# Parts of 320 and 128 columns instead of two halves in the second octet's second products

**Trace summary.** The page is one execution under the profiler, slowest core; times in us unless marked ns, Lnnn a source line. Parts: engine busy times, 40 slices in busy tenths (PEclk is TensorE's granted clock), DMA queues, the critical chain, the costliest instruction groups (busy, mean ns, idle before and its releaser), DMA issues.

```text
span 2645.1 us, 56690 instructions
## 1 busy us (share of the span) xinstructions
PE 2563.8 (97%) x21632; PEld 2169.4 (82%) x21632; DVE 2068.2 (78%) x3090; ACT 1509.5 (57%) x2558; POOL 832.4 (31%) x698
## 2 busy tenths in 40 slices
PE   8999799997999879999999999999999999999999
PEld 7999789997999768888788787787787887877877
DVE  5554677686555788888888888888888888888886
ACT  4444432213666556666666666666666666666665
POOL 0000264560000044334343343343333433433431
PEclk9999899998999989999999999999999999999999
DMA  6555100001556577777778877778777778787773
GB/s 239 181 180 194 36 1 1 1 1 52 186 191 239 199 213 210 224 218 210 226 211 218 228 211 216 215 209 229 217 211 224 214 209 224 209 215 215 208 214 107
DMA packets 276250, 476.58 MB, mean 180 GB/s; under 512 B 28584, under 2 KB 258984, under 8 KB 275880
## 3 DMA queue, kind: packets, MB, share of 16 engines
q1 hardware_dynamic: 261672, 447.63, 57.0%
q10 hardware_dynamic: 14336, 25.72, 4.2%
HBM read 319.09 MB, written 102.76 MB: 159 GB/s over the span
## 4 chain that ended last, share of the span: by engine, by line
PE 55%; DMA 3%; DVE 2%; SPq 2%; ACT 2%; issue 1%; ACTq 0%; DVEq 0%
PE d_bank L1105 44%; PE d_bank L1535 11%; DMA y<-y_spill 3%; DVE y L1395 1%; SPq L1184 1%; ACT y L1286 1%; SPq L1131 1%; ACT d_v L1285 1%; DVE d_y_res L1363 0%; ACTq L1131 0%; ACT y L1303 0%; DVE y L1339 0%; SPq L1201 0%; SPq L1165 0%; DVE d_stack L1354 0%
## 5 line engine op out<-in xcount | busy, mean ns | idle before, releaser
L1105 PE MATMUL d_bank<-d_v,d_w_hi 128*128 128x416 f32 (+5 forms) x5600 | 1177.5, 362 | 24.8 <-DVE d_v L1346 19.5
L1303 ACT ACTIVATE y<-d_bank,par 128x448 f32<-128x448 f32 (+1 forms) x1120 | 593.6, 596 | 526.6 <-PE d_bank L1105 520.0
L1105 PEld LDWEIGHTS d_bank<-d_v,d_w_hi 128*128 128x128 f32 (+2 forms) x5600 | 754.9, 187 | 134.0 <-issue 101.3
L1259 POOL CAST d_v<-d_v 64x896 fp32r<-64x896 f32 x448 | 520.8, 1163 | 993.7 <-ACT y L1286 963.7
L1105 PE MATMUL d_bank<-d_v,d_w_lo 128*128 128x416 f32 (+8 forms) x2800 | 711.9, 347 | 0.0
L1395 DVE TENSOR_SCALAR y<-d_bank,par 128x448 f32<-128x448 f32 x784 | 503.7, 678 | 119.6 <-PE d_bank L1105 117.6
L1105 PEld LDWEIGHTS d_bank<-d_v,d_w_lo 128*128 128x128 f32 (+2 forms) x2800 | 386.2, 187 | 10.3
L1535 PE MATMUL d_bank<-y,d_w_out 128*32 128x224 f32 x7168 | 371.7, 355 | 8.2 <-DVE y L1395 3.0
L1535 PEld LDWEIGHTS d_bank<-y,d_w_out 128*32 128x32 f32 x7168 | 209.5, 109 | 162.8 <-ACT y L1303 72.1
L1339 DVE SCALAR_TENSOR_TENSOR y<-y,coef 128x448 f32<-128x448 f32 x336 | 282.5, 867 | 30.4 <-DMA y<-y_spill 29.9
L1346 DVE TENSOR_TENSOR d_v<-y,d_v 128x448 fp32r<-128x448 f32 x336 | 206.9, 647 | 45.2 <-ACT y L1286 44.8
(11 more groups left out here) (125 smaller groups left out, 3100.9 us busy)
## 6 DMA issues: line engine op xcount, KB each, us to landing
y<-x_dram SPq DMA_DIRECT2D x84, 672.0 KB, 7.2
y<-y_spill SPq DMA_DIRECT2D x84, 672.0 KB, 9.6
y_spill<-c_y SPq DMA_DIRECT2D x28, 1792.0 KB, 6.3
d_x_res<-xr_dram SPq DMA_DIRECT2D x112, 448.0 KB, 6.6
out_dram<-d_res SPq DMA_DIRECT2D x224, 224.0 KB, 2.8
a_x<-x_dram SPq DMA_DIRECT2D x26, 1792.0 KB, 7.0
d_blocks<-y SPq DMA_DIRECT2D x444, 56.0 KB, 2.9
d_blocks<-y ACTq DMA_DIRECT2D x444, 56.0 KB, 2.8
```

Of the source, the lines that this page charges most:

```text
L1105: return nc.tensor.matmul(place_in(to, rows, cols), w, source, **flags)
L1259: nc.gpsimd.tensor_copy(two_rows_of_tiles(ring[half], WT, 2, r), two_rows_of_tiles(ring[half], tile, 2, r)).then_inc(mix_done, 1)
L1303: nc.scalar.activation(h[:, n % HB, cols], hid(k % OCT)[:, cols], ACT.Relu, bias=pv("hid_b")[:, k:k + 1]).then_inc(h_act, 1)
```

**Timings so far.**

| What | Value |
|---|---|
| time, median of 3 runs (lowest, highest) | 2646.01 us (2638.68, 2651.45) |
| profiled execution, its own time | 2647.08 us |
| span of the profiled execution | 2645.1 us, granted clock 0.99 |
| TensorE matmuls busy | 2563.8 us, 97% |
| weight loads busy (overlap the matmuls) | 2169.4 us, 82% |
| VectorE busy | 2068.2 us, 78% |
| ScalarE busy | 1509.5 us, 57% |
| second products (L1535) | 7168 matmuls, 371.7 us busy; 7168 weight loads, 209.5 us busy |
| combinations (L1376) | 448, 180.4 us busy, mean 444 ns, 34.5 us idle before them |

**Computes.**

```python
# layer 0: out = relu(x + softplus(scale) * bn(conv1x1(relu(bn(conv3x3(relu(bn(conv1x1(x)))))))))
# layer 1, 64 models of 16 channels, hidden size 128:
perception = concat([x] + eight shifted copies of x, axis=1)    # 9 * 16 rows per model
hdn = relu(einsum('bmchw,mdc->bmdhw', per_g, w1) + b1)          # 144 -> 128
dx = einsum('bmdhw,mcd->bmchw', hdn, w2) + b2                   # 128 -> 16
return x + dx
```

**Change tried.** The second octet's columns are split at 320 instead of at 224, in the second products (their source and the used part of the bank) and in the combinations. The first octet keeps its halves. The number of instructions and the total of columns stay as they are.

```diff
+LAST = 8 * NB
...
         def acc(o, half):
 
-            return banks[2 * o + half][:, 0:ROW]
+            cols = columns(half, o)
+            return banks[2 * o + half][:, 0:cols.stop - cols.start]
...
-        def columns(half):
-            return slice(half * ROW, half * ROW + ROW)
+        def columns(half, o=0):
+
+            split = COLS - LAST if o else ROW
+            return slice(split, COLS) if half else slice(0, split)
...
-                    nc.vector.scalar_tensor_tensor(res[:, o, columns(half)], acc(o, half), pv("out_b")[:, c:c + 1],
-                                                   x_res[:, step % 2, o, columns(half)], op0=ALU.add, op1=ALU.add)\
+                    nc.vector.scalar_tensor_tensor(res[:, o, columns(half, o)], acc(o, half), pv("out_b")[:, c:c + 1],
+                                                   x_res[:, step % 2, o, columns(half, o)], op0=ALU.add, op1=ALU.add)\
...
-                                           h[:, o * OCT + ORDER.index(j), columns(half)], start=not two, stop=two)
+                                           h[:, o * OCT + ORDER.index(j), columns(half, o)], start=not two, stop=two)
```

**Estimate beforehand.** TensorE was taken to set the last stage's pace, pausing only where it needs accumulator banks back, with the combination just on the path. 2646 us plus 19 (18 of delay, 1 or 2 of weight loads) gave 2665 us, range 2655 to 2672.

**Effect.** The kernel needs nearly the same time, 0.45% more.

The kernel with parts of 320 and 128 columns took 2655.63 us (median of 11 runs, 2649.56 to 2669.22), against 2645.16 us (11 runs, 2638.68 to 2653.07) for the kernel before. The ratio is 1.0045, with a 95% interval of 1.0033 to 1.0058. That is slower by 12 us as the ratio has it, with 9 to 15 us as the interval, and by 10.5 us between the medians. The profiled execution has a span of 2653.6 us, granted clock 0.988.

What follows compares the result with a forecast made beforehand.

Steps and rivals of the forecast that it cites:

- The first sum 0.16 us later: Second products, last stage: 96 more columns in the first part's closing set, at 1.7 ns each, delay its sum 0.16 us.
- Both combinations together as long as before: VectorE, second octet: 320 and then 128 columns take 0.47 and 0.34 us, again 0.81 us together.
- The delay reaches the next step's products whole: Stack products after the last combination: they come 0.16 us later in each step, 18 us over 111 steps.
- small hole: TensorE around the stack products: an earlier combination end gives back at most 0.1 us, the next set taking 0.31 against 0.2.
- Exposed weight loads, 1 or 2 us: TensorE's 128-column sets of second products: slightly exposed weight loads may add 1 or 2 us to the time.
- 18 us at the wait are 18 us in the time: TensorE's wait for the last combination: 0.16 us a step over 111 steps adds its whole 18 us to the kernel.
- slower by over 0.5%: Whole kernel's time: chance 0.78, against 0.17 for within 0.5% and 0.05 for faster by over 0.5%.
- The way to a faster kernel that the prediction named: Last combination: being short, it ends 0.1 us sooner after the last product, the hole closes, 2634 us; faster by over 0.5%: 0.05.

**Why the prediction was right in its mechanism and too high in its size.**

**The main cause.** The first products of the next step must wait until VectorE has read the last accumulator bank. With 96 columns more in the first part, its sum is complete 0.16 us later; VectorE stands idle meanwhile (0.52 us ahead of the two combinations instead of 0.36 us) and then needs the same 0.81 us for both parts. So the wait of TensorE's weight loads for these readouts, the combinations, rose from 23.9 to 41.5 us over 111 steps, and the kernel from 2645.16 to 2655.63 us. With other TensorE work put ahead of that wait in both kernels, the wait was gone and so was the difference: 2669.41 us with halves and 2666.12 us with 320 and 128. With the same two sizes in the other order, 128 first, the kernel took 2642.99 us, as before the change (ratio 1.0003, 0.9990 to 1.0015), so neither the sizes nor the number of forms cost anything that the time shows.

**The first sum 0.16 us later: right.** It had been sized as 96 columns of 1.7 ns, from the length of the phase of second products. The trace shows 0.159 us, and a split at 288 gave 0.108 us for 64 columns.

**Both combinations together as long as before: right.** 320 columns take 551 ns and 128 columns 342 ns, overlapped to 0.81 us, as for two times 224.

**The delay reaches the next step's products whole: right.** The stack products begin 0.159 us later after the first rest product; over 111 steps that is 17.6 us, where 18 were predicted. The prediction also saw a small hole of at most 0.1 us a step that an earlier end could give back; no run here brought the end forward, so its worth is open.

**Exposed weight loads, 1 or 2 us: wrong.** No row stood behind this term. The phase from the first second product to the first rest product is 3.182 us before and 3.181 us after, and 3.183 us with 128 and 320. The short parts cost TensorE nothing.

**18 us at the wait are 18 us in the time: wrong.** This is the step that made the sum too high. TensorE was taken to be held only where it needs the accumulator banks back. The time of the whole kernel grew by 10.5 us by the medians and by 12 us by the ratio, with 9 to 15 us as the interval. In the traces the last stage grew by 13.7 us: 17.6 us at the wait, less 3.4 us in the phase of the second products, where TensorE also waits for evictions in some steps, less some 0.4 us elsewhere. Some of these waits come from late loads of the input window: that phase was over 0.3 us longer than its usual 3.182 us in 14 steps before the change and in 12 after it. With the loads of the residual inputs cut to 16 columns, which leaves the residual wrong but takes DMA traffic away, it was so in no step, the sum of what it took over 3.182 us fell to 3.6 us, and the same change of split then made the last stage 17.0 us longer. So a delay at the wait reaches the stage nearly whole where these other waits are absent.

That the delay itself made them shrink from 13.0 to 9.6 us is not shown. Each figure is of one trace; the same sum was 14.3 us with a split at 288 columns and 16.8 us with 128 and then 320 columns, and VectorE's waits for the input window were 29.2 us before and 29.1 us after. Whether the few microseconds between 12 and 13.7 are more than scatter stays open too: the stages ahead of the last, unchanged, end anywhere within 12 us in the traces.

**The forecast of slower by over 0.5% as the likeliest case: missed.** The increase is 0.45%, and its interval lies on both sides of 0.5%. The measured time lies 0.6 us inside the low end of the range, 2655. With 13.7 us in place of 18 and no weight loads the sum gives 2660 us, still 4 us above the median that was measured.

**The way to a faster kernel that the prediction named** was a short last combination that ends sooner after the last product. The last combination did shrink, from 0.44 to 0.34 us, but it starts 0.26 us later, as VectorE comes to it only after 320 columns. (A gain of 0.1 us in 111 steps from 2646 us would have been 2635 us, and not the 2634 us that were put down.)

The Trainium skill, TensorEngine Tiling (Array Packing), PSUM Bottleneck, warns that tiling speeds up TensorE but not the reading of PSUM, and that the reading can then become the limit. The trace agrees for the last two banks of a step: they are finished 0.38 us apart, VectorE needs 0.37 us for one combination of 224 columns, and TensorE's weight loads wait for it in 111 steps.

**What to carry to other kernels.**

When a sum is read out in two parts and a wait stands behind the last, there are two chains: first sum ready plus both readouts, and last sum ready plus the last readout. Making the last part smaller helps only the second chain and lengthens the first by the columns moved, times the producer's time per column; find out which is longer by looking at whether the reader sits idle ahead of the first part or ahead of the last.

A delay at one wait of the busiest engine need not reach the end whole: here 17.6 us at the wait went with 13.7 us in the stage, and with 17.0 us where the engine's other waits had been taken away. Add up those other waits before multiplying a delay by the number of steps; they say how much could come back, and repeated traces how much they scatter by themselves.

**What the runs showed of the hardware that was not expected.**

The last sum could be read sooner than sums in the middle. Counting from the start of the last matmul of a set, and taking off its columns at 0.84 ns, a combination starts 0.33 us later for a first part (0.518 us at 224 columns, 0.599 at 320, 0.439 at 128), but 0.23 us later for the last part in the kernel with 128 and then 320 columns (0.501 us at 320), the only one in which VectorE waited for the last sum. Why the last is 0.10 us quicker was not tried.

Moving two products of 128 rows in between products of 32 rows made the typical step 0.29 us longer, and the kernel 25 us slower, for the same products, although the wait for the combinations was gone.
